# A recurrence's way in as three fp16 products, and the add of the experts' rows moved from VectorE to GpSimd

## The chip, the cores and the metric

The kernel runs on one core of a Trainium2 chip. The core has five engines that work side by side and wait for one another by semaphores: TensorE (PE, the matrix products; the loads of its weights are shown apart as PEld), VectorE (DVE), ScalarE (ACT), GpSimd (POOL) and SyncE (SP, which issues loads and stores). SBUF is the memory that engines work from, PSUM holds the banks into which TensorE writes. The metric is the device time of one execution in microseconds (us).

## The reference

Two decoder layers over 2,048 tokens of 256 elements (8 sequences of 256). The change touches the end of the first layer's experts and the second layer's first part, the recurrence:

```python
x = _layernorm(x + _L0_ffn_ref(x, ...))    # 8 experts, top-1 routing: one row of y for each token
x = _layernorm(x + _L1_attn_ref(x, ...))   # the recurrence

def _L1_attn_ref(x, W_in, conv_w, conv_b, W_g, b_g, forget_base, W_out):
    gi = jnp.einsum('btd,hd->bth', x, W_in)               # way in, 256 -> 2 x 512
    gate, xc = jnp.split(gi, 2, axis=-1)
    ...                                                   # xc = causal convolution of xc, 4 taps, + conv_b
    g = jnp.einsum('bth,gh->btg', xc, W_g) + b_g          # gates, 512 -> 2 x 512
    forget, inp = jnp.split(g, 2, axis=-1)
    alpha = jnp.exp(ALPHA_LOG_SCALE * jax.nn.softplus(forget_base) * jax.nn.sigmoid(forget))
    beta = jnp.sqrt(1.0 - alpha ** 2 + 1e-06)
    bterm = beta * jax.nn.sigmoid(inp) * xc
    _, h = lax.associative_scan(_scan_combine, (alpha, bterm), axis=1)   # h = alpha * h + bterm
    return jnp.einsum('bth,dh->btd', jax.nn.gelu(gate, approximate=False) * h, W_out)
```

Everything is fp32 at its interfaces.

## The kernel before

The stages follow one another, with a barrier between them. In the recurrence the 2,048 tokens go in 8 batches of 256 (one sequence each, `SEQ`); a batch has two token tiles of 128 rows (`TPB`), and its 512 hidden elements lie in four tiles of 128 (`HT`), which are worked on in two halves `p`. Each engine has a program written out by hand, `batch(b, par)`, that is run for b = 0 to 7 and holds work of several batches; that program is the only thing that sets the order on an engine, and semaphores set it between engines.

While batch b is the current one, the engines do, in this order:

- TensorE: the way in of batch b + 1 (`way_in`, tile `re_in`: 256 tokens by 1,024 outputs, four PSUM pairs `s`, in two banks that are used in turn; the convolution's half comes first, the gate's half second), two gate tiles of b (`re_g`), the way out of b - 1, a third gate tile, the transposes of batch b + 2 (`turn`, into `x_bank`), the fourth gate tile.
- ScalarE: copies the way in's first banks into `re_padded` (`conv_input`), square roots `re_beta`, tanh and exponential of the gates (`tile`), the gate's gelu from the way in's second banks (`gated_input`), the fp16 high halves of the convolution, and `tokens(b + 2)`, the copy of the transposed tokens to SBUF that the next way in reads.
- VectorE: half of the convolution of b + 1 (`convolve`), the entrance of b + 2 (`enter`: add of the experts' rows `re_y` to `tokens`, giving `rn_res`, and the statistics of its layer norm), the scans of b - 1 with the gating product `re_gh`, the other half of the convolution, the normalization of b + 2, the residual and layer norm of b - 1, `re_scaled`, `re_d`, `re_nb` of b for one half (`scale_input`, `decay`), the fp16 low halves `re_convl`, and the same three of the other half.
- GpSimd: `fetch(b + 3)`, which works out where the experts' rows of a later batch lie and gathers them by two indirect DMAs into `re_y`, the products `re_bterm` of b - 1 (`times_beta`, two), and the reciprocal roots of the two layer norms.

Two batches are entered before the loop, and the last two batches of the loop (6 and 7) enter none. The gates' products already are three fp16 products of split operands: a value is scaled, its fp16 copy is the high half, and what is left over, again in fp16, the low half; `high*high + high*low + low*high` makes up the product. The gates' weights are split at the end of the experts' stage by ScalarE (`re_w_gh`) and VectorE (`re_w_gl`), while GpSimd issues the first gathers (`Gates.gather`) before the barrier; `ex_passed` is a one-column instruction of GpSimd that those gathers wait for. The way in's products are plain fp32: two per output tile.

## Time and profile before

| | |
|---|---|
| time of the kernel, median of 3 runs | 1240.49 us (1237.5 to 1240.51) |
| time of the profiled execution | 1238.5 us |
| its span in the profile | 1236.7 us |
| mean granted clock of TensorE | 0.935 |
| busy: TensorE, VectorE, ScalarE, GpSimd | 86%, 78%, 56%, 31% |
| recurrence | about 787 to 1008 us of the span |

The span runs from the first to the last instruction that the profiler saw; what lies around it belongs to the time too. Busy shares are means over six stages that have different limits, so a stage's own rows decide. The granted clock is given as a share of 2.4 GHz.

### The profile page before, as it was taken

What the parts mean: (1) busy time and instruction counts of PE and PEld (TensorE: products, weight loads), DVE (VectorE), ACT (ScalarE), POOL (GpSimd) and SP (SyncE); (2) the same over time, 40 slices, a digit from 0 to 9 for tenths busy, and PEclk for the clock granted to TensorE, in tenths of its full rate; (3) what the DMA queues carried; (4) which work ended last, traced back from release to release, by engine and by line L of the source; (5) the groups of instructions that cost most, each with busy time, mean ns of one, the idle gap of its engine ahead of it and who ended that gap; (6) DMA issues with size and microseconds to landing.
All of it is one profiled execution on the core that took longest, in us unless ns stands there. A gap on an engine that the chain in (4) does not pass through costs nothing. (4 is left out here: it accounts for less than half of the span.)

```text
span 1236.7 us, 30089 instructions
## 1 busy us (share of the span) xinstructions
PE 1064.0 (86%) x10763; PEld 854.4 (69%) x10763; DVE 959.4 (78%) x2126; ACT 692.3 (56%) x1461; POOL 382.4 (31%) x535
## 2 busy tenths in 40 slices
PE   4899989999998799986279999489999849998796
PEld 3578778778787577765257777377878737776685
DVE  7688878877887588987937884669998658989597
ACT  3454444444545255555637776367778625555684
POOL 5122222221230256552220000414322225655232
PEclk9899999999999899997569999699999969999899
DMA  7000000200000230003336531300000000000011
GB/s 263 10 10 2 10 13 2 84 3 2 3 2 2 82 126 12 22 9 157 137 127 247 178 110 43 113 23 19 25 17 21 1 14 15 20 22 9 18 54 50
DMA packets 33493, 64.29 MB, mean 52 GB/s; under 512 B 7524, under 2 KB 23268, under 8 KB 30308
## 3 DMA queue, kind: packets, MB, share of 16 engines
q1 hardware_dynamic: 31844, 58.57, 13.5%
q0 software_dynamic: 1536, 4.20, 1.1%
q8 instruction: 73, 1.20, 0.4%
q14 instruction: 40, 0.33, 0.1%
HBM read 43.03 MB, written 12.39 MB: 45 GB/s over the span
## 5 line engine op out<-in xcount | busy, mean ns | idle before, releaser
L1151 ACT ACTIVATE ca_pth<-ca_turned 77x512 f16<-77x512 f32 x128 | 75.8, 592 | 101.3 <-PE ca_turned L1293 101.3
L395 ACT ACTIVATE wa_probs<-wa_scores,wa_minus_top 128x192 f32<-128x192 f32 x256 | 83.1, 436 | 80.0 <-DVE wa_minus_top L488 80.0
L1094 POOL TENSOR_TENSOR ca_z<-ca_z,ca_top 128x308 f32<-128x308 f32 x128 | 87.9, 698 | 113.5 <-DVE ca_top L1189 113.5
L351 POOL TENSOR_TENSOR wa_q<-wa_by_cos,wa_by_sin 128x256 f32<-128x256 f32 x32 | 23.3, 729 | 264.7 <-DVE wa_by_sin L483 264.7
L1194 DVE SCALAR_TENSOR_TENSOR ca_ptl<-ca_turned,ca_pth 77x512 f16<-77x512 f32 x128 | 87.0, 680 | 20.4 <-ACT ca_pth L1151 20.4
L1293 PE MATMUL ca_turned<-ident,ca_probs 128*77 128x128 f32 x512 | 87.0, 294 | 14.0 <-ACT ca_probs L1143 13.9
L406 ACT ACTIVATE wa_pth<-wa_turned 128x384 f16<-128x384 f32 x128 | 58.3, 505 | 72.5 <-PE wa_turned L715 72.5
L1293 PEld LDWEIGHTS ca_turned<-ident,ca_probs 128*77 128x77 f32 x512 | 57.4, 151 | 44.6 <-ACT ca_probs L1143 24.6
L640 PE MATMUL wa_scores<-wa_xh,wa_wh 128*128 128x256 f16 x256 | 70.9, 277 | 10.6 <-DVE wa_wl L467 8.7
L488 DVE TENSOR_REDUCE wa_minus_top<-wa_scores 128x2 f32<-128x384 f32 x128 | 62.3, 548 | 20.3 <-PE wa_scores L703 18.1
L715 PE MATMUL wa_turned<-ident,wa_probs 128*128 128x128 f32 x512 | 68.3, 275 | 7.8 <-ACT wa_probs L395 3.9
L640 PE MATMUL wa_scores<-wa_xl,wa_wh 128*128 128x256 f16 x256 | 71.0, 277 | 0.0
L640 PE MATMUL wa_scores<-wa_xh,wa_wl 128*128 128x256 f16 x256 | 70.9, 277 | 0.0
L1143 ACT ACTIVATE ca_probs<-ca_z 128x308 f32<-128x308 f32 x128 | 57.7, 451 | 23.2 <-POOL ca_z L1094 23.2
L536 DVE SCALAR_TENSOR_TENSOR wa_ptl<-wa_turned,wa_pth 128x384 f16<-128x384 f32 x128 | 64.8, 548 | 6.6 <-ACT wa_pth L406 6.5
L2584 PE MATMUL re_g<-re_convl,re_w_gh 128*128 128x256 f16 x256 | 69.8, 273 | 0.0
L2584 PE MATMUL re_g<-re_convh,re_w_gl 128*128 128x256 f16 x256 | 69.8, 273 | 0.0
L2584 PE MATMUL re_g<-re_convh,re_w_gh 128*128 128x256 f16 x256 | 69.8, 273 | 0.0
L2568 PE MATMUL re_in<-re_xt,re_w_in 128*128 128x256 f32 x256 | 61.2, 400 | 8.6 <-ACT re_xt L2335 8.6
L715 PEld LDWEIGHTS wa_turned<-ident,wa_probs 128*128 128x128 f32 x512 | 57.7, 141 | 15.3 <-issue 6.7
L1998 DVE SCALAR_TENSOR_TENSOR ex_hl<-ex_h,ex_hh 128x320 f16<-128x320 f32 x72 | 35.2, 488 | 37.4 <-ACT ex_h L1969 36.6
L2568 PEld LDWEIGHTS re_in<-re_xt,re_w_in 128*128 128x128 f32 x256 | 50.7, 201 | 18.2 <-issue 6.8
(388 smaller groups left out, 3639.1 us busy)
## 6 DMA issues: line engine op xcount, KB each, us to landing
ex_stage<-in_ew SPq DMA_DIRECT2D x16, 1024.0 KB, 7.0
slots<-slots_zeros SPq DMA_DIRECT2D x10, 512.0 KB, 6.1
ca_xs<-tokens SPq DMA_DIRECT2D x16, 256.0 KB, 2.4
ex_xe<-slots SPq DMA_DIRECT2D x11, 320.0 KB, 3.3
slots<-ex_y SPq DMA_DIRECT2D x9, 320.0 KB
wa_x_stage<-in_xt SPq DMA_DIRECT2D x8, 256.0 KB, 3.1
tokens<-in_x SPq DMA_DIRECT2D x1, 2048.0 KB, 15.3
ca_w<-in_xw SPq DMA_DIRECT2D x2, 1024.0 KB, 6.3
```

The costliest lines, as they stand in the source:

```text
L395: ins = act.activation(probs[2 * (u % 2) + t][:, h, t * WINDOW:t * WINDOW + SPAN], s_bank[i][:, t * SPAN:(t + 1) * SPAN], ACT.Exp, bias=mi ...
L406: act.activation(spans(pth[k][:]), spans(t_bank[h][:]), ACT.Copy, scale=PSCALE).then_inc(probs_high, 1)
L488: dve.tensor_reduce(minus_top[:, g % 2, i], s_bank[i][:, 0:2 * SPAN].rearrange("p (t s) -> p t s", t=2), AX.X, ALU.max, negate=True).then_ ...
L536: dve.scalar_tensor_tensor(out=spans(ptl[k][:]), in0=spans(t_bank[h][:]), scalar=PSCALE, in1=spans(pth[k][:]), op0=ALU.mult, op1=ALU.subtr ...
L640: ins = pe.matmul(bank[:, a * SEQ:(a + 1) * SEQ], weight[:, k, cols], x[:, par, k], start=(m == 0), stop=(m == 3 * KT_ - 1))
L715: ins = pe.transpose(t_bank[h][:, j * SEQ + t * P:j * SEQ + (t + 1) * P], probs[2 * (u % 2) + t][:, h, j * P:(j + 1) * P], ident[:])
L1094: pool.tensor_tensor(z[k][:, heads], z[k][:, heads], top[:, k, heads].unsqueeze(2).broadcast_to((P, UH, CTX)), ALU.subtract).then_inc(shif ...
L1151: act.activation(pth[k][0:CTX], t_bank[k][0:CTX], ACT.Copy, scale=PSCALE).then_inc(probs_high, 1)
L1194: dve.scalar_tensor_tensor(out=ptl[k][0:CTX], in0=t_bank[k][0:CTX], scalar=PSCALE, in1=pth[k][0:CTX], op0=ALU.mult, op1=ALU.subtract).then ...
L1293: ins = pe.transpose(t_bank[k][0:CTX, h * P:(h + 1) * P], probs[k][:, h], ident[:])
L2568: ins = pe.matmul(i_bank[s % 2][:, k], w_in[:, g, m * P:(m + 1) * P], xt[:, g], start=(g == 0), stop=(g == KT_ - 1))
L2584: ins = pe.matmul(g_bank[m][:, k], w[:, j, cols], x[par][:, j], start=(n == 0), stop=(n == 3 * HT - 1))
```

## The change

The way in becomes three fp16 products. The weights are scaled and split into `w_ih` and `w_il` at the end of the experts' stage (ScalarE two copies of 128x1024, VectorE two subtractions), their load moves from the kernel's opening loads to a place behind the first unit of the experts, and each batch's transposed tokens are split into `xth` (ScalarE, now inside the third gate tile's work, between its tanh and its next step) and `xtl` (VectorE, behind `re_convl`). The reads of the banks undo the scale. Apart from that, the add of the experts' rows moves from VectorE's `enter` into a new GpSimd function `add_rows`, behind `fetch` and ahead of `times_beta`.

```diff
@@ Gates, called at the end of the experts
+    def split_in_high(self, act):
+        act.wait_ge(self.in_loaded, 16)
+        for g in range(KT_):
+            act.activation(self.w_ih[:, g], self.w_in[:, g], ACT.Copy, scale=SCALE).then_inc(self.in_high, 1)
+
+    def split_in_low(self, dve):
+        for g in range(KT_):
+            dve.wait_ge(self.in_high, g + 1)
+            dve.scalar_tensor_tensor(out=self.w_il[:, g], in0=self.w_in[:, g], scalar=SCALE, in1=self.w_ih[:, g],
+                                     op0=ALU.mult, op1=ALU.subtract).then_inc(self.in_low, 1)
@@ GpSimd
+            def add_rows(b, par):
+
+                for t in range(TPB):
+                    pool.wait_ge(gathered[par], 16 * (b - par) + 32)
+                    if not first(b):
+                        pool.wait_ge(norm_in.ln_done, b * TPB)
+                    pool.tensor_tensor(norm_in.res[:, t], y[par][:, t], at(X, b * TPB + t), ALU.add).then_inc(entered, 1)
@@
                 if fetches:
                     fetch(b + 3, 1 - par)
+                if enters:
+                    add_rows(b + 2, par)
                 if before:
                     times_beta(b - 1, 0)
@@
             gates.gather(pool, slots, slot, 1)
+            add_rows(0, 0)
             root_in(0)
+            add_rows(1, 1)
             root_in(1)
             fetch(2, 0)
@@ ScalarE
             def tokens(b):
                 act.wait_ge(x_turned, b + 1)
-                act.activation(xt[:], x_bank[:], ACT.Copy).then_inc(x_ready, 1)
+                act.activation(xth[:], x_bank[:], ACT.Copy, scale=SCALE).then_inc(x_high, 1)
@@
-                tile(b, 2)
-                if enters:
-                    tokens(b + 2)
+                tile(b, 2, between=(lambda: tokens(b + 2)) if enters else None)
                 tile(b, 3)
@@ VectorE
+            def tokens_low(b):
+                dve.wait_ge(x_high, b + 1)
+                dve.scalar_tensor_tensor(out=xtl[:], in0=x_bank[:], scalar=SCALE, in1=xth[:],
+                                         op0=ALU.mult, op1=ALU.subtract).then_inc(x_ready, 1)
@@
                     low(b + 1, 1 - par, 1)
+                if enters:
+                    tokens_low(b + 2)
                 scale_input(b, par, 1)
@@ TensorE, way_in
+                        n = 0
                         for g in range(KT_):
-                            ins = pe.matmul(i_bank[s % 2][:, k], w_in[:, g, m * P:(m + 1) * P], xt[:, g],
-                                            start=(g == 0), stop=(g == KT_ - 1))
+                            for w, x in ((w_ih, xth), (w_ih, xtl), (w_il, xth)):
+                                ins = pe.matmul(i_bank[s % 2][:, k], w[:, g, m * P:(m + 1) * P], x[:, g],
+                                                start=(n == 0), stop=(n == 3 * KT_ - 1))
+                                n += 1
```

GpSimd at the recurrence's start, before. The two gathers of batch 1 are followed by the reciprocal roots of both batches' layer norms (`rn_rstd`), then by `fetch(2)`, of which `re_carry` is the first instruction.

```order
L2279 MEMSET re_tiny 128x1
L2140 DMA re_y<-slots,slot 128x256 x2
L155 TENSOR_TENSOR rn_rstd<-rn_var_eps,half 128x1 x4
L2285 TENSOR_TENSOR re_carry<-half 128x1
L2289 COPY re_where<-slot 128x2
L2285 TENSOR_TENSOR re_carry<-half 128x1
```

The same place now:

```order
L2306 MEMSET re_tiny 128x1
L2165 DMA re_y<-slots,slot 128x256 x2
L2329 TENSOR_TENSOR rn_res<-re_y,tokens 128x256 x2
L155 TENSOR_TENSOR rn_rstd<-rn_var_eps,half 128x1 x2
L2329 TENSOR_TENSOR rn_res<-re_y,tokens 128x256 x2
L155 TENSOR_TENSOR rn_rstd<-rn_var_eps,half 128x1 x2
L2312 TENSOR_TENSOR re_carry<-half 128x1
```

The adds of batch 0 stand behind the gathers of batch 1, and those of batch 1 behind the roots of batch 0.

VectorE at the same place, before: the normalization of batch 1, then batch 0's convolution in two halves (`re_conv`), then its low halves.

```order
L159 TENSOR_SCALAR tokens<-rn_res,rn_mv,rn_rstd 128x256 x2
L2449 TENSOR_SCALAR re_conv<-re_padded,re_hid 128x256 x2
L2452 SCALAR_TENSOR_TENSOR re_conv<-re_padded,re_hid,re_conv 128x256 x6
L2449 TENSOR_SCALAR re_conv<-re_padded,re_hid 128x256 x2
L2452 SCALAR_TENSOR_TENSOR re_conv<-re_padded,re_hid,re_conv 128x256 x6
L2473 SCALAR_TENSOR_TENSOR re_convl<-re_conv,re_convh 128x512 x2
```

Now:

```order
L159 TENSOR_SCALAR tokens<-rn_res,rn_mv,rn_rstd 128x256 x2
L2509 SCALAR_TENSOR_TENSOR re_xtl<-re_x,re_xth 128x512
L2485 TENSOR_SCALAR re_conv<-re_padded,re_hid 128x256 x2
L2488 SCALAR_TENSOR_TENSOR re_conv<-re_padded,re_hid,re_conv 128x256 x6
L2509 SCALAR_TENSOR_TENSOR re_xtl<-re_x,re_xth 128x512
L2485 TENSOR_SCALAR re_conv<-re_padded,re_hid 128x256 x2
L2488 SCALAR_TENSOR_TENSOR re_conv<-re_padded,re_hid,re_conv 128x256 x6
L2514 SCALAR_TENSOR_TENSOR re_convl<-re_conv,re_convh 128x512 x2
```

The low half of batch 0's tokens stands behind batch 1's normalization, and that of batch 1's between the two halves of batch 0's convolution.

VectorE in the middle of a batch of the loop, now (before, `re_scaled` came right behind the second `re_convl`):

```order
L2514 SCALAR_TENSOR_TENSOR re_convl<-re_conv,re_convh 128x512
L2513 REGISTER_ALU
L2514 SCALAR_TENSOR_TENSOR re_convl<-re_conv,re_convh 128x512
L2508 REGISTER_ALU
L2509 SCALAR_TENSOR_TENSOR re_xtl<-re_x,re_xth 128x512
L2493 REGISTER_ALU
L2496 SCALAR_TENSOR_TENSOR re_scaled<-re_ti,re_conv 128x512
L2503 SCALAR_TENSOR_TENSOR re_d<-re_E,re_T 128x512
L2504 REGISTER_ALU
L2505 SCALAR_TENSOR_TENSOR re_nb<-re_d 128x512
```

One instruction, `re_xtl`, is new there. On GpSimd the two `rn_res` of `add_rows` stand between the gathers of `fetch` and the two `re_bterm` in the same way.

## Rows read from the trace of the kernel before

**Rows 1.** Timeline of VectorE, an ordinary batch (start, us, engine, line, operation, count, idle before).

```profile
863.74 0.69 DVE L2484 TENSOR_TENSOR re_gh<-re_gate,re_h 128x512 f32<-128x512 f32 x1
...
873.44 1.29 DVE L2473 SCALAR_TENSOR_TENSOR re_convl<-re_conv,re_convh 128x512 f16<-128x512 f32 x2
875.33 0.69 DVE L2460 SCALAR_TENSOR_TENSOR re_scaled<-re_ti,re_conv 128x512 f32<-128x512 f32 x1 [0.61 <-ACT re_ti L2369]
...
880.74 0.41 DVE L2431 TENSOR_TENSOR rn_res<-re_y,tokens 128x256 f32<-128x256 f32 x1
...
882.06 0.75 DVE L2431 TENSOR_TENSOR rn_res<-re_y,tokens 128x256 f32<-128x256 f32 x1
...
883.71 1.36 DVE L2480 TENSOR_TENSOR_SCAN re_h<-re_alpha,re_bterm 128x256 f32<-128x256 f32 x2
...
887.11 0.69 DVE L2484 TENSOR_TENSOR re_gh<-re_gate,re_h 128x512 f32<-128x512 f32 x1
```

**Rows 2.** Timeline of GpSimd, the same batch.

```profile
874.46 1.08 POOL L2293 DMA_INDIRECT re_y<-slots,re_where  x1 [0.31 <-issue]
...
881.26 2.68 POOL L2304 TENSOR_TENSOR re_bterm<-re_scaled,re_beta 128x512 f32<-128x512 f32 x2 [5.71 <-ACT re_beta L2380]
```

**Rows 3.** Timelines of TensorE and ScalarE, then the tile's durations (ns, min/median/max).

```profile
874.72 7.17 PE L2568 MATMUL re_in<-re_xt,re_w_in 128*128 128x256 f32 x32 [0.83 <-ACT re_xt L2335]
...
878.47 0.60 ACT L2342 ACTIVATE re_padded<-re_in 128x512 f32<-128x512 f32 x1 [1.13 <-PE re_in L2568]
...
L2568 PE MATMUL re_in<-re_xt,re_w_in x32: 379/379/478, 874.7 to 881.5; 128*128 128x256 f32 x32
```

**Rows 4.** Timelines of VectorE and GpSimd while batch 6 is the current one.

```profile
933.54 0.69 DVE L2484 TENSOR_TENSOR re_gh<-re_gate,re_h 128x512 f32<-128x512 f32 x1
...
950.96 2.49 POOL L2304 TENSOR_TENSOR re_bterm<-re_scaled,re_beta 128x512 f32<-128x512 f32 x2 [9.39 <-ACT re_beta L2380]
...
952.26 2.32 DVE L2480 TENSOR_TENSOR_SCAN re_h<-re_alpha,re_bterm 128x256 f32<-128x256 f32 x2 [1.71 <-POOL re_bterm L2304]
...
956.53 0.69 DVE L2484 TENSOR_TENSOR re_gh<-re_gate,re_h 128x512 f32<-128x512 f32 x1
```

**Rows 5.** TensorE's first and last of 48 fp16 products; the page's costliest groups.

```profile
858.45 0.27 PE L2584 MATMUL re_g<-re_convh,re_w_gh 128*128 128x256 f16 x1
...
863.58 0.27 PE L2584 MATMUL re_g<-re_convh,re_w_gl 128*128 128x256 f16 x1
...
L351 POOL TENSOR_TENSOR wa_q<-wa_by_cos,wa_by_sin 128x256 f32<-128x256 f32 x32 | 23.3, 729 | 264.7 <-DVE wa_by_sin L483 264.7
```

**Rows 6.** Timelines of the engines from the recurrence's start to its first scan.

```profile
789.48 0.95 POOL L2140 DMA_INDIRECT re_y<-slots,slot  x1 [0.31 <-issue]
...
793.98 9.57 PE L2568 MATMUL re_in<-re_xt,re_w_in 128*128 128x256 f32 x32 [0.75 <-ACT re_xt L2335]
...
814.56 0.47 ACT L2366 ACTIVATE re_tf<-re_g,re_half_bias 128x256 f32<-128x256 f32 x1 [5.48 <-PE re_g L2584]
...
826.66 8.60 PE L2568 MATMUL re_in<-re_xt,re_w_in 128*128 128x256 f32 x32 [3.20 <-ACT re_xt L2335]
...
831.84 0.60 ACT L2342 ACTIVATE re_padded<-re_in 128x512 f32<-128x512 f32 x1 [1.13 <-PE re_in L2568]
...
837.07 1.36 DVE L2480 TENSOR_TENSOR_SCAN re_h<-re_alpha,re_bterm 128x256 f32<-128x256 f32 x2
```

**Rows 7.** Timelines of VectorE and GpSimd at the end of the experts.

```profile
778.10 4.62 DVE L2134 SCALAR_TENSOR_TENSOR re_w_gl<-ex_w_g,re_w_gh 128x1024 f16<-128x1024 f32 x4
...
781.17 1.60 POOL L1950 TENSOR_TENSOR ex_passed<-ident 128x1 f32<-128x1 f32 x1 [150.82 <-DMA slots<-ex_y]
...
787.61 0.42 DVE L2431 TENSOR_TENSOR rn_res<-re_y,tokens 128x256 f32<-128x256 f32 x1 [4.89 <-PEq L1774]
```

**Rows 8.** Windows: length, busy of PE, PEld, DVE, ACT, POOL, TensorE's granted clock, DMA.

```profile
408.45:412.05 3.60, 1.83 (x18) 1.62 (x18) 0.69 (x1) 1.02 (x3) 0.00 (x0) 1.00 0.00 0
826.70:829.60 2.90, 2.90 (x7) 2.36 (x8) 2.01 (x3) 1.51 (x4) 0.00 (x0) 0.50 0.00 0
```

More of the change, by code:

```diff
@@ L1869, in experts @@
         w_g = sb("w_g", [P, HT, 2 * HID])
+        gates.hold(ctx, nc)
         passed = sb("passed", [P, 1])
@@ L1931, in _ @@
             unit(0, 0, 0, loads=True)
+            gates.load_in(sp)
             gates.load_gates(sp, w_g)
@@ L2013, in _ @@
             take_y(end - 1)
+            gates.split_in_low(dve)
             gates.split_low(dve, w_g)
@@ L2358, in gated_input, with tile @@
                     act.wait_ge(in_done, 4 * b + 2 + p + 1)
-                    act.activation(gate[par][:, 2 * p:2 * p + 2], i_bank[p][:], ACT.Gelu).then_inc(in_read, 1)
-            def tile(b, m):
+                    act.activation(gate[par][:, 2 * p:2 * p + 2], i_bank[p][:], ACT.Gelu, scale=UNSCALE).then_inc(in_read, 1)
+            def tile(b, m, between=None):
                 p, k = divmod(m, 2)
```

33 lines of the change are left out of this document (23 added, 10 removed).

## The prediction

> **What bounds the kernel now.** The change touches the last microseconds of the experts' stage and the recurrence behind it. The chain of waits that ended last lies in the final stage and says nothing here, so I read the recurrence batch by batch from the engines' timelines.
>
> First an ordinary batch. [Rows 1] are VectorE's: the second gating product (`re_gh`) starts at 863.74 in one batch and, as the last row shows, at 887.11 in the next, so a batch takes 23.37 us. The reader is to see two instructions that are longer than their kind: the second add of the experts' rows (`rn_res`, 0.75, where the first one of the same batch took 0.41) and the first pair of scans (1.36). [Rows 2] show GpSimd at those moments: its two products `re_bterm` start at 881.26 and end 2.68 later, at 883.94. VectorE and GpSimd exclude one another when both read two tiles of SBUF: whichever came second waited for the other's end.
>
> So two chains of almost equal length meet at the scan at 883.71. One is VectorE's own work. The other starts at the same `re_gh`: way out on TensorE, residual, statistics, the split of the convolution that ends at 873.44 + 1.29 = 874.73, then TensorE's way in at 874.72 [rows 3], whose second bank reaches ScalarE at 878.47, a table load, `re_beta`, and the two `re_bterm`. The scan that had begun 0.23 before their end was held until then.
>
> Which chain counts is shown by a batch of the kernel before itself. While batch 6 runs, no further batch enters, so VectorE lacks both adds and all statistics of an entrance, about 3 us between the adds' first row and the scan [rows 1]. Yet [rows 4] its `re_gh` came 956.53 - 933.54 = 22.99 us after the one before: the batch became 0.38 shorter, the scan waited 1.71 for `re_bterm`, and then ran into the second one (2.32 for the pair). The bound is the second chain.
>
> **The change part by part.**
>
> *Way in, TensorE.* Before, 32 passes in fp32 a batch, 7.17 from first start to last end [rows 3]; less the last one's own 0.38 and divided by 31, a step of 0.219. After, 48 fp16 products of the shape of the gates' `re_g`. Of those, 48 take from 858.45 to 863.58 between first and last start [rows 5], 0.109 each. That is 7.0 against 5.2 us, 1.8 less of TensorE's time. But what the chain needs is the second of four banks: 16 x 0.219 = 3.50 before, 24 x 0.109 = 2.62 after, a gain of 0.88.
>
> *Split of the tokens.* Before, TensorE waited for ScalarE's copy alone and began at 874.72. After, ScalarE writes the high half earlier (ahead of a tanh, a table load and an exponential), and VectorE writes the low half behind the two `re_convl`. The instruction is new. Below, its cost is bounded by `re_convl`, same shape, two in 1.29; above by `re_scaled`, 0.69 [rows 1]. I take 0.68, with 0.61 to the next start. It then lies from 874.65 to 875.33, the interval between two starts being a little shorter than an instruction, exactly where `re_scaled` starts now after an idle 0.61. That wait for ScalarE hides it; without it, 0.61 a batch would be added to VectorE. TensorE starts 0.15 after its end, at 875.48, 0.76 later than before. Against the 0.88 gained, the second bank comes 0.12 earlier.
>
> *Adds on GpSimd.* Removed from VectorE: the adds' 0.41 and 0.75 with a gap of 0.04 each, 1.24 a batch. Added on GpSimd: two adds of 128x256. The trace has none alone; half of an undisturbed `re_bterm` (two in 2.49, [rows 4]) gives 0.62, the 128x256 product `wa_q` 0.73 [rows 5]. They stand behind the issue of two gathers that end at 874.46 + 1.08 = 875.54 [rows 2], and so meet `re_scaled`, `re_d` and `re_nb` on VectorE, all of two SBUF operands. What VectorE loses lies between nothing (each add falls into one of its waits) and both at full length, 1.46. I take 0.6: the first add gets in behind `re_scaled` at 876.0, part of it while `re_d` waits for ScalarE's exponential anyway; the second holds `re_nb`. VectorE then arrives at the scan at 883.71 - 1.24 + 0.6 = 883.1, and there it must wait: `re_bterm`, no longer pushed by VectorE's second add, takes 2.49 instead of 2.68 and, with the bank 0.12 earlier, ends at 883.63 instead of 883.94. The scan ends 0.31 earlier. The rest of the 1.24 becomes waiting; even at the full 1.46 VectorE would arrive at 883.93 and the batch would be as long as now.
>
> The Trainium skill (GPSIMD Engine Reference, Engine selection) speaks against this move: it wants an elementwise add of two inputs on VectorE and calls GpSimd about twice as slow. By its figure an add is an estimated 0.82; the rows above give 0.62 to 0.73. By the one as by the other the scan waits for `re_bterm`.
>
> So five batches (1 to 5) gain 0.31, together 1.55; batch 6 has only the earlier bank, 0.1 at most.
>
> *Start of the recurrence.* Here the order on GpSimd counts. It issues the gathers of batch 1 first, until 789.48 + 0.95 = 790.43 [rows 6]; VectorE added batch 0's rows meanwhile, from 787.61 [rows 7], and now the adds stand behind the gathers: adds to 791.7, statistics (0.87 a tile: the two adds of [rows 1] stand 0.91 apart, with a gap of 0.04) to 792.9, root and normalization to an estimated 793.95. The adds of batch 1 wait for that, and the first low half stands on VectorE behind all of batch 1's entrance: adds to 795.3, statistics 796.4, roots and normalization 797.5, low half 798.2, first way in 798.35 instead of 793.98, 4.4 late. Then the second low half stands between the two convolutions of batch 0; the way in of batch 1 starts at about 807.85 and waits half way for banks that ScalarE frees only after that convolution, until 814.6. ScalarE's first gate comes at 817.35 instead of 814.56: 2.8 late.
>
> That is given back in batch 0. Before, ScalarE worked on without a break, and read the second bank of batch 2 at 831.84 after a wait of 1.13, because the way in had started late (826.66, after an idle 3.20: the copy of the tokens stood behind the table load) and at the lower clock. After, that copy stands ahead of the table load, so the way in starts at about 827.75 and is done with the second bank at 830.7. ScalarE gets there itself only when its gates are through, 2.8 late, at 831.0, and reads the second bank at 831.55. VectorE reaches its first scan at about 837.2, where it starts at 837.07 now and is held by `re_bterm`. Net 0. The bounds: +2.8, all of it kept, and -1, if the start is less late.
>
> *End of the experts' stage.* Two more ScalarE copies and two more VectorE subtractions of 128x1024 (four in 4.62, [rows 7]) stand ahead of those of the gates, 2.3 more for VectorE. It sat idle for 4.89 at the barrier that GpSimd's gathers hold up, so 2.6 of idle time are left: I take +0.1 for gathers issued beside it. One cost is open: GpSimd's one-column `ex_passed` took 1.60 and ended 0.05 after the last subtraction. If it can't get between them at all, everything behind it comes 2.3 later. Bounds 0 and 2.3; I take the lower since it has the same two subtractions ahead of it as before.
>
> *Loads.* The 1 MB of way-in weights is queued behind unit 0 of the experts; the weights issued after it are split two units later. Nothing.
>
> **Sum**, against the profiled execution (1238.5; span 1236.7): 0.1 + 0 - 1.55 - 0.1 = -1.6. The median of before is 1240.49, 2.0 above the profiled one; put on the median, -1.6 gives 1238.9.
>
> **The rivals.**
>
> *VectorE's time comes through* (faster). If VectorE's chain bounds ordinary batches, 1.24 is won five times: 6.2, giving 1234.3. For it: both chains met within 0.23. Against it: [rows 4], where 3 us less of VectorE's work won 0.38.
>
> *TensorE's clock falls* (slower). TensorE's wait ahead of the way in grows from 0.83 [rows 3] by the 0.76 to 1.6. After the idle 3.20 the granted clock was 0.50, the lower of its two levels [rows 8]; then the two banks that the chain needs take 5.1 instead of 2.6. Six times 2.5 less 1.6: 1253.9. It decides from the point where a wait of that length lowers the clock. Against it: the stretch from 408.45, with only 1.83 of 3.60 busy, passed at 1.00 [rows 8].
>
> *The adds are paid in full, and the start is not given back.* The Trainium skill (SBUF — State Buffer, Who interferes with whom) states that a VectorE instruction with two SBUF inputs and a GpSimd instruction that reads SBUF lock each other out for a whole instruction. By that rule nothing of the adds is shared: both at 0.73 take back the 0.31 of each batch, and if the start keeps its 2.8 the time is 1243.3. The trace agrees with the lock (0.75 for 0.41); whether the adds meet VectorE's waits no row shows.
>
> *GpSimd is starved at the experts' end*: -1.6 + 2.3, 1241.2, no change. With the rival above it would be slower, 1245.6.
>
> **How the numbers follow.** About 0.3%, 3.7 us, is what a measurement of this kernel can tell from no change. Forecast, own range 1236 to 1242.5: 0.58. VectorE's time through: 0.19. Clock: 0.05. Adds and start: 0.10. Starved: 0.08. From 1234 to 1244 lies all but the clock and the worst sums of the last two. Faster by over 0.3%: 0.19 and the lower edge of the forecast, 0.23. Slower: the clock and those sums, 0.12. No change: 0.65.
>
> **What would show it.** The two `re_bterm` in 2.5 and the scan held to their end; `re_gh` to `re_gh` of 23.1 in batches 2 to 5; `re_xtl` at 0.68 directly before `re_scaled`, with no new wait there; `re_d` or `re_nb` lengthened by GpSimd's adds; the first way in 4.4 later, the first scan about where it is. I am wrong if `re_gh` to `re_gh` falls below 22.7, if the first scan moves by more than 1, if the clock is below 1.00 between 830 and 970, or if VectorE becomes the last at the barrier.

## The result, and the profile after

The changed kernel takes 1242.78 us (median of 12 runs, 1241.07 to 1245.03) where the kernel before took 1238.86 beside it: a ratio of 1.0031, interval 1.0023 to 1.0039, so about 3.8 us slower. The forecast was 1.6 less; it had been put on a median of before of 1240.49, and on 1238.86 it would be 1237.3. Its profiled execution took 1243.8 with a span of 1242.0 (granted clock 0.934).

The stages say more than the sum. All are differences of start or end times in the timelines: *to the barrier*, from the end of the experts' last product to GpSimd's `re_tiny` behind the barrier; *first scan*, from there to the second `re_gh` of the first batch that is scanned; *batch behind*, from there to the next batch's second `re_gh`; *four batches*, the mean of the next four, in which batches 3 to 6 are the current ones (5 fetches nothing, 6 enters none); *recurrence*, from the experts' last product to the last way out; *behind*, from there to the end, stages that the change does not touch.

| | to the barrier | first scan | batch behind | four batches | recurrence | behind | both |
|---|---|---|---|---|---|---|---|
| before | 10.72 | 52.94 | 23.26 | 23.20 | 228.23 | 231.70 | 459.93 |
| before, second profile | 10.65 | 53.11 | 23.25 | 23.20 | 228.36 | 231.71 | 460.07 |
| changed | 12.96 | 55.17 | 25.01 | 23.23 | 234.78 | 228.40 | 463.18 |
| changed, second profile | 12.87 | 55.33 | 25.03 | 23.22 | 234.92 | 228.42 | 463.34 |

The recurrence lost 6.55: 2.2 ahead of the barrier, 2.2 up to the first scan, 1.75 in one batch, and 0.4 in the rest. The mean of the four batches hides differences: while batches 3, 4 and 5 are current, a batch takes 23.31, 23.33 and 23.64 where it took 23.37, 23.25 and 23.18; while batch 6 is, 22.65 instead of 22.98. The stages behind gave 3.3 back. Two profiles of a kernel agree within 0.2 in each column.

**Ahead of the barrier**, VectorE and GpSimd, changed kernel; it answers to [rows 7]:

```profile
780.08 2.35 DVE L2159 SCALAR_TENSOR_TENSOR re_w_il<-re_w_in,re_w_ih 128x1024 f16<-128x1024 f32 x2
782.35 4.62 DVE L2148 SCALAR_TENSOR_TENSOR re_w_gl<-ex_w_g,re_w_gh 128x1024 f16<-128x1024 f32 x4
...
783.14 3.88 POOL L1952 TENSOR_TENSOR ex_passed<-ident 128x1 f32<-128x1 f32 x1 [150.88 <-DMA slots<-ex_y]
...
791.75 0.10 POOL L2306 MEMSET re_tiny<- 128x1 f32 x1 [2.20 <-POOLq L1774]
```

`ex_passed`, one column, was ready at 783.14 and ended at 787.02, 0.05 behind the last of six subtractions that follow one another on VectorE without a gap. It did not get between them, and the gathers and the barrier waited. VectorE's idle time ahead of the barrier stayed at 4.86 (4.89 before), since the barrier moved with it.

**Up to the first scan**, TensorE, VectorE and GpSimd, answering to [rows 6]:

```profile
802.54 0.40 PE L2616 MATMUL re_in<-re_xth,re_w_ih 128*128 128x256 f16 x1 [3.10 <-DVE re_xtl L2509]
...
837.58 4.49 DVE L2488 SCALAR_TENSOR_TENSOR re_conv<-re_padded,re_hid,re_conv 128x256 f32<-128x256 f32 x6
843.61 1.27 DVE L2521 TENSOR_TENSOR_SCAN re_h<-re_alpha,re_bterm 128x256 f32<-128x256 f32 x2
...
838.71 2.67 POOL L2339 TENSOR_TENSOR re_bterm<-re_scaled,re_beta 128x512 f32<-128x512 f32 x2 [11.12 <-ACT re_beta L2422]
```

From the barrier the first way in starts 10.79 later, 4.35 more than before. `re_bterm` has caught that up (838.71 is 46.96 behind the barrier, before it was 47.08). VectorE has not: its convolution is late, `re_bterm` falls into it, and the six instructions take 4.49 instead of 2.45. The same two rows in the kernel before, where `re_bterm` comes behind the convolution:

```profile
831.50 2.45 DVE L2452 SCALAR_TENSOR_TENSOR re_conv<-re_padded,re_hid,re_conv 128x256 f32<-128x256 f32 x6
...
834.62 2.68 POOL L2304 TENSOR_TENSOR re_bterm<-re_scaled,re_beta 128x512 f32<-128x512 f32 x2 [17.16 <-ACT re_beta L2380]
```

The clock has a part in this too. At the recurrence's start TensorE runs at the lower clock until 28.7 behind the experts' last product here, until 22.1 in the kernel before. In e3 and e6 below, which keep the late adds, it ends 24.4 and 25.4 behind that product, and the first scan is 54.33, 0.84 sooner. That the clock alone makes these 0.84 is not shown.

**The batch behind**, TensorE, then its way out as a tile (ns, min/median/max), then windows as in [rows 8]:

```profile
843.86 0.27 PE L2633 MATMUL re_g<-re_convh,re_w_gl 128*128 128x256 f16 x1
847.67 0.70 PE L2642 MATMUL re_out<-re_w_out,re_gh 128*128 128x256 f32 x2 [3.53 <-DVE re_gh L2525]
...
L2642 PE MATMUL re_out<-re_w_out,re_gh x16: 379/514/631, 847.7 to 852.7; 128*128 128x256 f32 x16
...
848.50:851.90 3.40, 3.40 (x10) 2.65 (x9) 2.78 (x8) 2.73 (x5) 0.00 (x0) 0.50 0.00 0
844.14:847.67 3.53, 0.00 (x0) 0.00 (x1) 3.37 (x7) 2.28 (x6) 0.50 (x1) 1.00 0.00 0
...
870.00:975.00 105.00, 90.69 (x737) 78.70 (x735) 98.51 (x233) 83.79 (x142) 35.79 (x41) 1.00 0.06 19
```

TensorE was through with the shorter way in and two gate tiles at 844.14 and waited 3.53 for `re_gh`. Behind that wait the granted clock is 0.50, the lower of its two levels (1.2 against 2.4 GHz), and the way out took 5.41 instead of 3.72. From 870 to 975 it is 1.00.

**An ordinary batch**, VectorE, then GpSimd and ScalarE; it answers to [rows 1 to 3]:

```profile
871.93 0.69 DVE L2525 TENSOR_TENSOR re_gh<-re_gate,re_h 128x512 f32<-128x512 f32 x1
...
882.84 0.68 DVE L2509 SCALAR_TENSOR_TENSOR re_xtl<-re_x,re_xth 128x512 f16<-128x512 f32 x1
883.52 0.90 DVE L2496 SCALAR_TENSOR_TENSOR re_scaled<-re_ti,re_conv 128x512 f32<-128x512 f32 x1
884.50 1.06 DVE L2503 SCALAR_TENSOR_TENSOR re_d<-re_E,re_T 128x512 f32<-128x512 f32 x1
885.59 1.09 DVE L2505 SCALAR_TENSOR_TENSOR re_nb<-re_d 128x512 f32<-128x512 f32 x1
...
887.26 2.45 DVE L2488 SCALAR_TENSOR_TENSOR re_conv<-re_padded,re_hid,re_conv 128x256 f32<-128x256 f32 x6
...
891.26 1.95 DVE L2521 TENSOR_TENSOR_SCAN re_h<-re_alpha,re_bterm 128x256 f32<-128x256 f32 x2
...
895.24 0.69 DVE L2525 TENSOR_TENSOR re_gh<-re_gate,re_h 128x512 f32<-128x512 f32 x1
...
883.76 2.37 POOL L2329 TENSOR_TENSOR rn_res<-re_y,tokens 128x256 f32<-128x256 f32 x2
889.27 2.80 POOL L2339 TENSOR_TENSOR re_bterm<-re_scaled,re_beta 128x512 f32<-128x512 f32 x2 [3.14 <-ACT re_beta L2422]
...
886.49 0.60 ACT L2381 ACTIVATE re_padded<-re_in 128x512 f32<-128x512 f32 x1 [0.71 <-PE re_in L2616]
```

In the kernel before, VectorE had at this place:

```profile
876.31 0.69 DVE L2467 SCALAR_TENSOR_TENSOR re_d<-re_E,re_T 128x512 f32<-128x512 f32 x1 [0.28 <-ACT re_E L2374]
...
878.36 2.46 DVE L2452 SCALAR_TENSOR_TENSOR re_conv<-re_padded,re_hid,re_conv 128x256 f32<-128x256 f32 x6
```

The two adds on GpSimd last 2.37 (0.72 to 0.73 each, 1.42 for the pair in e5, where nothing holds them) and hold `re_scaled`, `re_d` and `re_nb`, 0.90, 1.06 and 1.09 instead of 0.69. Of these 0.98, 0.28 fall into the wait that `re_d` had before, so the convolution behind comes 0.71 later in the batch (887.26 - 871.93 = 15.33, before 878.36 - 863.74 = 14.62). The second bank is 0.17 earlier in the batch (886.49 - 871.93 = 14.56, before 878.47 - 863.74 = 14.73), and `re_bterm` starts as much earlier, but takes 2.80: VectorE's convolution, until 889.71, holds its first instruction. From `re_gh` to `re_gh`, 23.31 against 23.37: 0.06 won.

Batch 5 is another case. GpSimd, VectorE and TensorE while it is current:

```profile
926.76 1.94 POOL L2329 TENSOR_TENSOR rn_res<-re_y,tokens 128x256 f32<-128x256 f32 x2
...
930.30 0.68 DVE L2509 SCALAR_TENSOR_TENSOR re_xtl<-re_x,re_xth 128x512 f16<-128x512 f32 x1
...
931.04 0.28 PE L2616 MATMUL re_in<-re_xth,re_w_ih 128*128 128x256 f16 x1 [2.32 <-DVE re_xtl L2509]
```

No `fetch` stands ahead of its adds, so they run earlier, ahead of `re_xtl`, which starts 11.72 behind `re_gh` (918.58) instead of 10.91. The way in is late by that, and the batch takes 23.64.

**Behind the recurrence**, windows over the same work, three of before, then three of the changed kernel (the seventh column is the granted clock); last, the first product of the final stage in both:

```profile
1143.60:1147.00 3.40, 3.24 (x22) 2.66 (x22) 2.06 (x4) 1.31 (x4) 1.36 (x2) 0.50 0.01 2
1164.10:1170.90 6.80, 5.06 (x24) 3.52 (x25) 2.50 (x4) 2.53 (x6) 0.00 (x0) 0.50 0.21 80
1225.50:1228.90 3.40, 2.76 (x14) 1.96 (x15) 1.23 (x3) 0.00 (x0) 0.38 (x1) 0.50 0.22 77
...
1165.84 0.58 PE L2996 MATMUL bf_up<-bf_xh,bf_sign 128*128 128x256 f16 x2 [4.29 <-PEq L1341]
```

```profile
1151.90:1155.30 3.40, 3.25 (x39) 2.60 (x40) 2.82 (x9) 1.39 (x5) 1.36 (x2) 1.00 0.03 7
1170.90:1177.70 6.80, 5.00 (x31) 3.88 (x32) 2.50 (x4) 3.04 (x7) 0.00 (x0) 0.75 0.21 78
1232.10:1235.50 3.40, 2.78 (x26) 2.50 (x27) 2.00 (x5) 0.00 (x0) 0.36 (x1) 1.00 0.24 79
...
1172.70 0.55 PE L3045 MATMUL bf_up<-bf_xh,bf_sign 128*128 128x256 f16 x2 [3.81 <-PEq L1341]
```

Of these three stretches of work, all ran at the lower clock before; after, half of one did. The idle time at the last barrier is 0.5 shorter too.

### The profile page after: what moved, and what is told of

It reads as the page before. It is cut to its first block and busy times, and to the rows that moved or that the text cites. A ratio compares the mean times of both kernels' runs of the same rounds, so it can differ in the third digit from the quotient of the medians.

```text
span 1242.0 us, 30365 instructions
## 1 busy us (share of the span) xinstructions
PE 1049.0 (84%) x10891; PEld 840.8 (68%) x10891; DVE 966.6 (78%) x2120; ACT 694.0 (56%) x1463; POOL 399.7 (32%) x551
## 5 line engine op out<-in xcount | busy, mean ns | idle before, releaser
L1283 PE MATMUL ca_scores<-ca_km,ca_q 64*128 64x308 f32 x256 | 53.5, 496 | 10.3 <-PEq L2205 4.9
L733 PE MATMUL wa_out<-wa_vh,wa_pth 128*128 128x65 f16 x512 | 54.5, 196 | 5.9 <-issue 5.7
```

## The experiments

My account after the first comparison was the one in the table: three losses (the subtractions, the late start, the lower clock) and one gain that the adds eat. The rivals were that the fp16 way in itself costs the time, and that the adds on GpSimd cost it in every batch. All results in one table, each ratio against the kernel before on the same chip:

| run | to the barrier | first scan | batch behind | four batches | recurrence | behind | both, less 459.93 | median, ratio (interval) |
|---|---|---|---|---|---|---|---|---|
| e1_adds_on_vector | 12.93 | 53.81 | 26.10 | 23.02 | 231.77 | 230.20 | +2.0 | 1241.13, 1.0019 (1.0009 to 1.003) |
| e2_adds_alone | 10.72 | 55.01 | 23.34 | 23.16 | 231.00 | 228.74 | -0.2 | 1238.56, 0.9994 (0.9985 to 1.0003) |
| e3_split_early | 10.64 | 54.33 | 24.79 | 23.23 | 233.25 | 228.76 | +2.1 | 1243.51, 1.0035 (1.0019 to 1.005) |
| e4_first_adds_on_vector | 12.89 | 52.77 | 25.01 | 23.23 | 231.81 | 234.53 | +6.4 | 1246.21, 1.0053 (1.0038 to 1.0067) |
| e4_again | 13.01 | 52.68 | 24.98 | 23.23 | 231.73 | 234.90 | +6.7 | 1246.05, 1.0048 (1.0032 to 1.0065) |
| e5_adds_at_residual | 12.92 | 55.24 | 24.70 | 22.87 | 231.40 | 228.53 | 0.0 | 1239.42, 1.0002 (0.9992 to 1.0012) |
| e6_let_pass | 11.35 | 54.33 | 24.98 | 23.23 | 231.71 | 229.95 | +1.7 | 1240.20, 1.0014 (1.0000 to 1.0027) |
| e7_three_mends | 11.39 | 53.59 | 24.71 | 22.88 | 228.21 | 228.43 | -3.3 | 1236.23, 0.9983 (0.9973 to 0.9994) |
| e8_fill | 11.34 | 53.51 | 23.79 | 23.26 | 230.95 | 228.80 | -0.2 | 1238.01, 0.9995 (0.9987 to 1.0004) |
| e9_busy | 11.32 | 53.32 | 22.94 | 22.84 | 227.65 | 228.44 | -3.8 | 1235.57, 0.997 (0.9957 to 0.9983) |
| f1_two_more | 12.91 | 53.80 | 23.25 | 23.20 | 231.49 | 231.92 | +3.5 | 1242.93, 1.0025 (1.0012 to 1.0039) |
| f2_delay2 | 10.64 | 53.07 | 23.26 | 23.20 | 228.90 | 230.94 | -0.1 | 1239.70, 1.0006 (0.9998 to 1.0015) |
| f3_delay4 | 10.62 | 53.00 | 23.26 | 23.20 | 231.11 | 231.87 | +3.1 | 1242.16, 1.0028 (1.0019 to 1.0037) |

The profile's sum of both parts agrees with the ratio within 1.3 us in every row but that of e3 (there 1.0 more is lost in the experts themselves, ahead of both parts).

One difference in the recurrence column lies in none of the columns ahead of it: the recurrence's last batch. It takes 19.94 or 19.95 in e1, e5 and e7, and 21.3 to 22.95 in the other kernels without a delay (21.58 before, 21.63 changed). Ahead of the next stage's first products TensorE waits 2.82 or 2.83 in all of them. Behind that wait the clock is at the lower level in the others, and not in these three; here before, then e7:

```profile
976.45 3.60 PE L969 MATMUL re_in<-ca_xt,ca_w 128*128 128x256 f32 x8 [2.82 <-ACT ca_xt L914]
...
978.91 1.96 PE L969 MATMUL re_in<-ca_xt,ca_w 128*128 128x256 f32 x8 [2.83 <-ACT ca_xt L914]
```

So 1.6 to 1.7 us of what e1, e5 and e7 show are the clock in that batch, and not the edit's work there.

### The way in alone

`add_rows` is taken out and the add put back into VectorE's `enter`; the rest of the change stays.

> The changed kernel with the experts' rows added on VectorE again, as before, everywhere; the way in stays three fp16 products. My account of the loss (changed against before, in the two profiles): 2.3 us at the experts' end, where ex_passed took 3.88 instead of 1.60; 2.3 until the first scan, because the first batches' adds stand behind the gathers on GpSimd; 1.75 in the batch behind it, whose way out ran at the lower granted clock (5.41 for 16 passes instead of 3.72); nothing in ordinary batches, where the earlier bank of the way in is eaten by the adds. By it this kernel keeps the first loss, is rid of the second and third, and an ordinary batch takes 23.1 to 23.3: 1239.5 to 1241. Rival, the fp16 way in itself costs the time (VectorE's low half of the tokens, TensorE's longer wait): as the changed kernel, 1242.8, with the first scan as late. The page should show ex_passed near 3.9 still and the first scan 2.3 to 3 later than before, not 6.5.

Only half as expected: the first loss stays (`ex_passed` 3.89), most of the second is gone (0.87 is left, as in f1 below, where it goes with the clock), and a batch is 0.12 shorter than before while batches 3 to 5 are current and 0.34 while batch 6 is. But the lower clock in the batch behind stays, and longer (idle 4.57, and 0.50 from 843.6 to 850.4; 26.10). So that loss belongs to the fp16 way in, not to the late scan. The convolution ahead of the first scan is held here too:

```profile
833.43 4.50 DVE L2480 SCALAR_TENSOR_TENSOR re_conv<-re_padded,re_hid,re_conv 128x256 f32<-128x256 f32 x6
```

It starts 43.42 behind the barrier (43.97 before, 45.83 in the changed kernel). So the hold of 2.0 comes with the fp16 way in, whose `re_bterm` is earlier (44.6 behind the barrier, 47.1 before), and not with the late adds.

### The adds alone

The kernel before with `add_rows` and its two calls; fp32 way in.

> The kernel before with the adds on GpSimd alone (the way in stays fp32, no split of weights or tokens). My account: nothing is lost at the experts' end (from the experts' last product to the barrier's end 10.7, as before); the first scan is late by 2 to 2.5, as in the changed kernel; in the batch behind it TensorE is busy longer with its fp32 way in and does not wait 3.5 ahead of the way out, so the granted clock stays and that batch takes 23.3, not 25.0; ordinary batches take 23.4 to 23.7, since the adds hold VectorE and no earlier bank of the way in makes up for it. In all 1240.5 to 1242.5. Rival, the lower clock of that batch comes from the late scan and not from the fp16 way in: 25.0 here too, and 1243. Rival, the adds cost nothing and all is in the way in: 1239.

The first scan is 2.1 late, as expected, and the batch behind is at the full clock:

```profile
844.32 3.72 PE L2601 MATMUL re_out<-re_w_out,re_gh 128*128 128x256 f32 x16 [0.53 <-DVE re_gh L2492]
```

With the longer way in TensorE waits 0.53 there instead of 3.53. Ordinary batches are as long as before, not longer: the loop's adds on GpSimd cost nothing by themselves. The time of the whole is the same (0.9994) for another reason: the recurrence is 2.8 longer, and the stages behind give 3.0 back. The Trainium skill (GPSIMD Engine Reference, Engine selection) advises VectorE for such an add and calls GpSimd about twice as slow for it. The trace agrees on the single add, 0.72 there against 0.41; the time of a batch did not follow it.

### The weights' split elsewhere

The splits go ahead of the experts' last units: `all_units(act, unit, gates.split_in_high)`, and `split_in_low` on VectorE in the same way.

> The changed kernel with the split of the way-in weights moved ahead of the last units of the experts, on ScalarE and VectorE. My account: the two added subtractions of VectorE keep GpSimd's one-column ex_passed waiting; with only four behind it again, as before, ex_passed takes 1.6, the gathers and the barrier come 2.3 earlier, and if the units lose nothing by the two copies and subtractions ahead of them the time is 1240.5. Rival one: what is won at the barrier is lost in the units, since their products wait for VectorE and ScalarE: 1242 to 1243, with the end of the last unit later by 1 to 2. Rival two: the barrier does not bound the start, and the first way in stays where it is: 1242.8.

`ex_passed` is back at 1.61 and the barrier at 10.64. But the units took 1.04 more (first to last product 140.22 against 139.18), and the last batch 22.95 instead of 21.63, so the median is no better than the changed kernel's. Its runs lie between 1237 and 1248, and that spread I can't explain.

### A gap in the row of subtractions

```diff
+            if j == 1:
+                dve.wait_ge(passed, 1)
             dve.wait_ge(self.g_high, j + 1)
```

> The changed kernel with one wait more: between the first and the second subtraction of the gates' weights VectorE waits until GpSimd's ex_passed is done. My account: ex_passed is kept from starting only by the row of subtractions, so it runs in 0.1 to 0.3 in that gap, the gathers behind it start 3.7 earlier, and the three subtractions that are left (3.4) end before the barrier does. From the experts' last product to the barrier's end 9.2 to 9.6 instead of 12.96 (10.72 in the kernel before): 1242.8 less 3.5, 1239.3. Rival, ex_passed is slow for another reason (the stores that it waits for): it still takes over 1.5 and the barrier stays at 12.9: 1242.8. Rival, the barrier then waits for VectorE, which lost time: 10.5 to 11.

GpSimd in this kernel:

```profile
783.16 0.47 POOL L1952 TENSOR_TENSOR ex_passed<-ident 128x1 f32<-128x1 f32 x1 [150.82 <-DMA slots<-ex_y]
783.90 1.85 POOL L2167 DMA_INDIRECT re_y<-slots,slot  x1 [0.27 <-POOL ex_passed L1952]
786.06 1.93 POOL L2167 DMA_INDIRECT re_y<-slots,slot  x1 [0.30 <-issue]
```

`ex_passed` takes 0.47 once it is let in, which settles that nothing else made it slow. The barrier came only 1.6 earlier, not 3.5: the gathers' issue, 0.99 and 0.96 with VectorE at rest, took 1.85 and 1.93 beside the three subtractions that are left (until 787.16).

### The same loss in the kernel before

Two more subtractions, into a spare place, ahead of the four in the kernel before; nothing else.

> The kernel before with nothing of the change, but two more subtractions of 128x1024 on VectorE at the experts' end (their results go to a spare place). My account: ex_passed waits for them, 3.8 instead of 1.60, and the barrier ends 2.2 later (12.9 instead of 10.7 behind the experts' last product); of the rest of the recurrence nothing moves but what the clock does. If the stages behind stay at 231.7, the time is 2.2 more than the kernel before; if they answer to the moment at which they start, between 1 less and 2.2 more. Rival, ex_passed is slow in the changed kernel for another reason (the moved load, the copies): 10.7 here and no change.

```profile
779.75 2.35 DVE L2137 SCALAR_TENSOR_TENSOR ex_spare<-ex_w_g,re_w_gh 128x1024 f16<-128x1024 f32 x2
...
782.80 3.89 POOL L1951 TENSOR_TENSOR ex_passed<-ident 128x1 f32<-128x1 f32 x1 [150.82 <-DMA slots<-ex_y]
```

12.91 to the barrier, as in the changed kernel, and 3.1 us of time. The subtractions alone make the loss of 2.2 at the barrier. The other 0.9 lie ahead of the first scan (53.80): there the lower clock at the recurrence's start lasts until 25.5 behind the experts' last product, 22.1 in the kernel before.

### The first adds, and the loop's adds

In the changed kernel only `add_rows(0, 0)` and `add_rows(1, 1)` are replaced by adds in VectorE's `enter`.

> The changed kernel with only the adds of the first two batches, ahead of the loop, on VectorE again; the adds inside the loop stay on GpSimd. My account: the first way in starts about 3.5 earlier in the stage than in the changed kernel, the first scan is within 0.5 of where it was before (less the 2.3 at the experts' end), and TensorE no longer idles 3.5 ahead of the way out behind it, so that its granted clock stays at 1.00 there: 1242.8 less 2.3 less 1.75, 1238.8; without the clock's part 1240.5. Rival, the adds in the loop are what costs, by holding VectorE's instructions in every batch: 1242 to 1243, and the ordinary batch stays at 23.3.

The first scan is where it was before (52.77), and the adds alone have it 2.1 late (e2), so these two calls are the second loss. The first way in starts 9.07 behind the barrier, though, still 2.6 later than before: of its 4.35, 1.7 are the adds' and the rest goes with the low half, which stands behind batch 1's entrance here too. That rest does not reach the first scan. The lower clock behind it stays, against my account. And yet it is the slowest kernel, since the stages behind took 234.5. A second look:

> The kernel with the first two batches' adds on VectorE, a second time. Its recurrence was 3.0 shorter than the changed kernel's, and yet it was the slowest kernel of all, since the stages behind the recurrence took 234.5 (228.4 to 231.7 elsewhere), with the lower clock in four stretches there. If that was how the windows of the lower clock fell in that session, it now gives 1239 to 1242 with 228 to 231 behind the recurrence; if it belongs to the kernel, 1246 and 234 again.

It belongs to the kernel: 234.90 and 1246 again.

Then the loop's adds, moved on GpSimd behind the roots of the batch ahead:

```diff
-                if enters:
-                    add_rows(b + 2, par)
...
                 if enters:
                     root_in(b + 2)
+                if fetches:
+                    add_rows(b + 3, 1 - par)
...
             fetch(2, 0)
+            add_rows(2, 0)
```

> The changed kernel with the adds in the loop moved on GpSimd: those of batch b + 3 stand behind the roots of batch b + 2, where VectorE works on the residual, which reads PSUM, instead of ahead of re_bterm. My account of an ordinary batch: the adds hold re_scaled, re_d and re_nb (0.90, 1.06 and 1.09 instead of 0.69 each, 1.0 in all), VectorE's convolution then runs into re_bterm, which takes 2.80 instead of 2.49, and so eats the 0.18 that the way in's second bank comes earlier. Here re_scaled, re_d, re_nb are back at 0.69, the two re_bterm take 2.5, and a batch is 0.3 shorter: 23.0 from re_gh to re_gh, 1.5 in all: 1241.3. Rival, VectorE's chain bounds: its whole 1.24 comes through, 22.1 to 22.3 a batch, 1237. Rival, where the adds stand does not matter: 23.3 and 1242.8. The loss at the experts' end and the late start stay in all three.

VectorE, then GpSimd, one batch:

```profile
882.56 0.69 DVE L2497 SCALAR_TENSOR_TENSOR re_scaled<-re_ti,re_conv 128x512 f32<-128x512 f32 x1
883.54 0.69 DVE L2504 SCALAR_TENSOR_TENSOR re_d<-re_E,re_T 128x512 f32<-128x512 f32 x1 [0.28 <-ACT re_E L2417]
884.26 0.69 DVE L2506 SCALAR_TENSOR_TENSOR re_nb<-re_d 128x512 f32<-128x512 f32 x1
...
875.57 1.42 POOL L2329 TENSOR_TENSOR rn_res<-re_y,tokens 128x256 f32<-128x256 f32 x2 [6.21 <-DVE tokens L159]
...
888.30 2.49 POOL L2339 TENSOR_TENSOR re_bterm<-re_scaled,re_beta 128x512 f32<-128x512 f32 x2 [5.54 <-ACT re_beta L2423]
```

The adds take 1.42 and hold nobody, `re_bterm` takes 2.49, and the batch is 23.0: the 0.3 that I had expected of the change itself. VectorE's 1.24 does not come through beyond that; `re_bterm` bounds. Against the changed kernel the recurrence is 3.4 shorter, 1.4 by these batches and 1.7 by the clock in the last one.

### The mends together, and the idle stretch

The gap, the first adds on VectorE and the loop's adds at the residual in one kernel:

> The changed kernel with three mends together: that wait at the experts' end, the first two batches' adds on VectorE, and the loop's adds at the residual. By the stages measured so far: to the barrier 9.4 (before 10.72), from there to the first second gating product 52.8 (52.94), from the first to the last of these 156.4 to 158.5 (157.85), the batch behind the first scan still 24.7 to 25.0 at the lower clock: 1 to 2 less than the kernel before, 1237.5. Rival, a shorter start moves TensorE's idle stretches so that the lower clock lasts longer in the stages behind, as in the run with the first adds on VectorE: 1240 or more.

Faster than the kernel before, as expected in the sum, but not by the account: to the barrier it is 11.39 instead of 9.4, and the recurrence is as long as before (228.21 and 228.23), the clock in the last batch included. The whole gain of 3.3 lies in the stages behind, which none of the mends touches. Then two ways to take TensorE's idle stretch away. First, in the batch behind alone, its third gate tile ahead of the way out:

> The kernel with three mends, and in the batch behind the first scan alone TensorE does its third gate tile ahead of the way out instead of behind it, so that the tile's 2.6 us fill the 3.5 that it idles there (the batch is taken out of TensorE's loop for that). My account: with that the granted clock stays at 1.00 there, the way out's 16 passes take 3.72, and the batch takes 23.0 to 23.5 instead of 24.7 to 25.0: 1.5 less than the kernel with three mends. Rival, the idle stretch there is not what lowers the clock: 24.7 and no change. Rival, the way out comes later behind the tile and holds the residual: 24 at the full clock.

```profile
842.13 3.72 PE L2648 MATMUL re_out<-re_w_out,re_gh 128*128 128x256 f32 x16 [0.93 <-DVE re_gh L2531]
...
848.47 0.66 PE L2608 MATMUL re_x<-ident,re_xs 128*128 128x128 f32 x4 [2.63 <-DMA re_xs<-tokens]
```

The way out is back at 3.72, but the load is awaited for 2.63 now and the next `re_gh` for 2.02, and behind each of these waits there is a stretch at the lower clock; this batch and the next take 23.79 and 24.62. The stall moved. Second, with products that do nothing (TensorE's loop has that batch taken out, as in the run before):

```diff
+                if swap:
+                    for _ in range(30):
+                        pe.matmul(o_bank[:, 0], w_gh[:, 0, 0:P], convh[par][:, 0], start=True, stop=True)
                 if before:
                     way_out(b - 1)
```

> The kernel with three mends, and in the batch behind the first scan TensorE fills its idle 3.5 ahead of the way out with 30 products of the gates' shape (3.3 us at 0.109 each), whose result the way out overwrites; nothing else moves. My account: the idle stretch lowers the clock, so with it filled the granted clock stays at 1.00, the way out starts where it did and takes 3.72, and that batch takes 23.0 instead of 24.7: 1.7 less than the kernel with three mends, 1234.5. Rival, the stretch has nothing to do with the clock, which falls there anyway: 24.7 and 1236.2. Rival, the saved time is lost again further on, where another stretch falls to the lower clock: batch at 23.0 and 1236.2.

```profile
838.28 3.44 PE L2666 MATMUL re_out<-re_convh,re_w_gh 128*128 128x256 f16 x30
841.99 3.72 PE L2648 MATMUL re_out<-re_w_out,re_gh 128*128 128x256 f32 x16 [0.27 <-DVE re_gh L2531]
...
838.00:860.00 22.00, 20.33 (x167) 17.39 (x165) 20.75 (x54) 16.44 (x29) 8.40 (x12) 1.00 0.08 25
```

The clock stays at 1.00 and the batch takes 22.94, 1.77 less. With the idle stretch filled and nothing else moved, that shows it as the cause of the lower clock in this batch. The median is the lowest of all, 1235.57, 0.997 of the kernel before, but the intervals of this kernel and the one with three mends overlap. Of the 1.77 only 0.6 are left at the recurrence's end, since its last batch took 21.64 instead of 19.94, and 3.3 of the 3.8 won over the kernel before lie in the stages behind.

### The stages behind

Second profiles of both kernels:

> The kernel before, unchanged, for a second profile of it. In the first one the recurrence (from the experts' last product to the last way out) took 228.23, and the stages behind it 231.70; in the changed kernel 234.78 and 228.40. The change touches nothing in the stages behind it. If they differ from execution to execution with the granted clock, this profile shows 228 to 230 there with a recurrence of 228 again; if the changed kernel really wins 3 there, it shows 231.5 to 232 again.

> The changed kernel, unchanged, for a second profile of it. My account of its loss: 12.9 to the barrier's end, 24.5 to 25.1 in the batch behind the first scan, 23.3 in ordinary ones, and so 233 to 235 in the recurrence, again; the stages behind it at 228 to 231, as they fall. If the batch behind the first scan shows 23.3, the lower clock there was chance and not a part of the loss.

Each agrees with the first profile to 0.2 in every stage, the stages behind included. So their 3.3 are no chance. Then delays in the kernel before: two and four products of 128x512 on VectorE, into spare places, ahead of the recurrence's last gating product.

> The kernel before with two more products of 128x512 on VectorE (results to a spare place) ahead of the last gating product of the recurrence: everything behind it starts 1.2 later and is not changed. If the stages behind the recurrence took 3 less in the changed kernel only because they start at another moment against TensorE's lower clock, they now take 228.5 to 230.5 and the time is 0 to 2 less than the kernel before, in spite of the delay. If the moment does not matter: 231.7 there and 1.2 more than the kernel before.

> The same with four products: everything behind starts 2.4 later. If the moment matters: 228 to 234 in the stages behind, another value than in the kernel before, and the time anywhere from 1.5 less to 5 more. If not: 231.7 there and 2.4 more than the kernel before.

The recurrence ends 0.7 and 2.9 later. The moment moves the stages behind, but only from 231.7 to 230.94 and 231.87: not by the 3.3. The kernel with three mends says the same: its recurrence ends as long behind the experts as that of before, and 228.43 follow.

## Why the prediction was wrong

- *Way in.* Right: 24 products to the second bank instead of 16, 0.93 sooner after TensorE's start (886.49 - 883.67 = 2.82 against 3.75); 0.88 had been said.
- *Split of the tokens.* Right: `re_xtl` 0.68, directly ahead of `re_scaled`; TensorE starts 0.76 later, and the second bank comes 0.17 earlier where 0.12 had been worked out. With the adds on VectorE (e1) the ordinary batches gain just these 0.12; batch 6 gains 0.34, where I had said 0.1 at most.
- *Adds on GpSimd.* VectorE arrives at the scan 0.64 earlier (19.33 behind `re_gh`, before 19.97), as said. The step that failed is "`re_bterm` ... takes 2.49 instead of 2.68": it took 2.80. I had freed it from VectorE's second add and not looked at the convolution. The adds take 0.71 from VectorE, where I said 0.6, and push the convolution's end past `re_bterm`'s start. My own 0.6 would have done it: the convolution ended at 878.36 + 2.46 = 880.82, with 0.6 at 881.42, and `re_bterm` was to start at 881.14. I also took five batches for equal, and the one that fetches nothing lost 0.46. The 0.31 a batch was there to be had, with the adds elsewhere (e5).
- *Start.* The first way in is 4.35 late, as said (4.4). "Net 0" failed: `re_bterm` did come back to its old time, but I had VectorE reach its scan without a hold, while `re_bterm` falls into its convolution (4.49 instead of 2.45). That it does so without the late adds too (e1, 4.50) takes away what the fp16 way in might have given back. 2.2 stayed, within the bound of 2.8.
- *End of the experts.* "I take the lower since it has the same two subtractions ahead of it as before" failed. What counts is the row behind the moment at which `ex_passed` is ready: it goes on until the last subtraction. The upper bound, 2.3, was the price (2.2).
- *The clock.* I had it as a rival ahead of the way in. There the wait of 1.6 came (2.32 in batch 5) and the clock stayed at 1.00. It fell at a place that I had not looked at: the shorter way in leaves TensorE idle 3.53 ahead of one way out, at 1.75.
- *Loads.* Right: the experts' products take 139.11 from first to last, before 139.18.
- *Behind.* I had counted nothing there; it gave back 3.3. Without that the loss would have been 6.6.

Two of the rivals came together, the adds paid with the start not given back and GpSimd starved; for both I had 1245.6, which is 5.1 more than before. With the clock's 1.75 and less the 3.3, neither of which I had, that is 3.6, near the 3.8 measured. That the time fell between 1234 and 1244, where I had put nearly all, is luck: without the 3.3 it is 1246. Two of the signs of being wrong came as well: the first scan moved by over 1, and the clock fell between 830 and 970.

With the three losses and that gain, 2.2 + 2.2 + 1.75 + 0.4 - 3.3 = 3.25 (0.4 for the remaining batches and the tail), against 3.8 by the ratio. What stays open is the cause behind the recurrence: 0.5 of it is the shorter idle time at the last barrier, the rest goes with the stretches of the lower clock, and neither the moment alone (f2, f3) nor one edit accounts for them: the adds alone have 228.74 there (e2), the way in alone 230.20 (e1), and e4, with the way in and the loop's adds, 234.5. Nor does the time at the lower clock alone: the mean granted clock of these stages is 0.94 before, 0.96 in the changed kernel, and 0.94 in e4, which is 2.8 longer than before.

## What to carry to other kernels

A small instruction of GpSimd that becomes ready beside a row of VectorE's two-operand instructions can be kept out until the row ends: `ex_passed` was, by subtractions of 1.2 us each without a gap (1.60 behind four, 3.88 and 3.89 behind six), and a wait for it in the row let it in (0.47). It is no rule for every row: between the instructions of the convolution `re_bterm` did get in, and both became longer (4.49 for six instead of 2.45). What decides is open. Look for what becomes ready beside such a row. When work is handed to GpSimd, its place counts more than its length: beside VectorE's residual, which reads PSUM, the adds were free (e5), beside `re_scaled`, `re_d` and `re_nb` they cost what the change had won. And an engine that is made faster waits longer somewhere; for TensorE, find that wait before calling it free, and compare kernels stage by stage, the untouched stages too: here the fastest kernels owe most of what they win over before to stages that nobody edited.

## What the hardware showed that I had not expected

- The issue of an indirect gather on GpSimd took 1.85 and 1.93 beside VectorE's subtractions, 0.96 and 0.99 at the same place without them. The Trainium skill (SBUF — State Buffer, Who interferes with whom) tells of GpSimd kept from generating descriptors by a VectorE copy, and not by `tensor_tensor`; here it was slower beside subtractions (`scalar_tensor_tensor`) of two SBUF operands.
- An idle stretch of 3.5 on TensorE (4.6 in e1) was followed by the lower clock in all of e1 and e3 to e7, waits of 2.63 and 2.02 in e8 as well; the 1.6 ahead of each way in were not. The length alone does not decide: the 2.32 of batch 5 was not followed by it, and 2.82 ahead of the next stage's first products was in eleven kernels and not in e1, e5 and e7. Thirty products without a use, 3.44 long, were worth 1.77 in that batch.
- Stages that no edit touches differed by 6.5 us between kernels (228.4 to 234.9) and by 0.4 at most between two profiles of one kernel.
